# Two layer norms worked out from the variance of the norm before them, and layer 2's weights loaded during its norm

### Which function is being tuned?

```python
def _layernorm(x, axis=-1, eps=1e-05):
    m = jnp.mean(x, axis=axis, keepdims=True)
    v = jnp.var(x, axis=axis, keepdims=True)
    return (x - m) / jnp.sqrt(v + eps)

xn = _layernorm(x); x = x + L0_attn(xn) + L0_ffn(xn)
xn = _layernorm(x); x = x + L1_attn(xn) + L1_ffn(xn)   # L1_attn: _ln(xn, eps 1e-6) * scale + bias first
xn = _layernorm(x); x = x + L2_attn(xn) + L2_ffn(xn)   # sliding window + latents; token-shift gated ffn
xn = _layernorm(x); x = x + L3_attn(xn) + L3_ffn(xn)   # L3_ffn: layer_norm(xn, eps 1e-12) * nw + nb first
```

### Which lines change?

`layernorm` gets an argument `again`: a second destination with its own eps, scale and bias, computed in the same stage from the same centred values and the same variance. The second norms of blocks 1 and 3 become this. All twelve weight loads of layer 2 are issued on SyncE's queue during the norm in front of it, into tiles that live longer, and its four load stages go.

```diff
-def layernorm(nc, m, src, dst, eps, width=P, scale=None, bias=None, after=None, loads=()):
+def layernorm(nc, m, src, dst, eps, width=P, scale=None, bias=None, after=None, loads=(), again=None):
...
+            dst2, eps2, scale2, bias2 = again
+            work2 = own.enter_context(sbuf(nc, "ln_work_again", [P, TOK]))
+            epst2 = own.enter_context(sbuf(nc, "ln_eps_again", [P, 1]))
...
                     act.activation(work[w, cs(c)], work[w, cs(c)], ACT.Exp, scale=-0.5).then_inc(inverted, 1)
+                    if again is not None:
+                        act.activation(work2[w, cs(c)], var[w, c, :], ACT.Ln, bias=epst2[w, :], scale=1.0 + eps2)\
+                           .then_inc(logged_again, 1)
+                        act.wait_ge(logged_again, c + 1)
+                        act.activation(work2[w, cs(c)], work2[w, cs(c)], ACT.Exp, scale=-0.5).then_inc(inverted_again, 1)
...
+                if again is not None:
+                    dve.memset(epst2[:], eps * eps2).then_inc(eps_set, 1)
...
+                    if again is not None:
+                        dve.wait_ge(inverted_again, c + 1)
+                        dve.tensor_tensor(dst2[w, cs(c)], cen[w, cs(c)], work2[w, cs(c)], ALU.mult).then_inc(normed_again, 1)
+                        dve.wait_ge(normed_again, c + 1)
+                        dve.tensor_scalar(dst2[w, cs(c)], dst2[w, cs(c)], scale2, bias2, ALU.mult, ALU.add)\
+                           .then_inc(scaled_again, 1)
...
-        layernorm(nc, m, m.xn, y, 1e-12, scale=m.col("L3_ffn_attn_nw"), bias=m.col("L3_ffn_attn_nb"),
+        layernorm(nc, m, m.x, m.xn, LN_EPS, again=(y, 1e-12, m.col("L3_ffn_attn_nw"), m.col("L3_ffn_attn_nb")),
...
-        layernorm(nc, m, m.xn, y, 1e-6, scale=m.col("L1_attn_ln1_scale"), bias=m.col("L1_attn_ln1_bias"), loads=loads)
+        layernorm(nc, m, m.x, m.xn, LN_EPS, loads=loads,
+                  again=(y, 1e-6, m.col("L1_attn_ln1_scale"), m.col("L1_attn_ln1_bias")))
...
-        load_all(nc, [(w[:, 0, :], inp["L2_ffn_W_r"]), (w[:, 1, :], inp["L2_ffn_W_k"]), (w[:, 2, :], inp["L2_ffn_W_v"])])
...
-        load_all(nc, [(wv[:], inp["L2_attn_wv"])])
...
-        load_all(nc, [(wg[:, 0, :], inp["L2_attn_wgq"]), (wg[:, 1, :], inp["L2_attn_wgq"]),
-                      (wg[:, 2, :], inp["L2_attn_wgk"]), (wg[:, 3, :], inp["L2_attn_wgv"])])
...
-        load_all(nc, [(w[:, 0, :], inp["L2_attn_wq"]), (w[:, 1, :], inp["L2_attn_wk"]), (w[:, 2, :], inp["L2_attn_w_out"]),
-                      (wr[:], inp["L2_attn_r_out_w"])])
+        r.wv, r.wg = sb("w_v", [P, P]), sb("w_latent", [P, 4, LAT])
+        layernorm(nc, m, m.x, m.xn, LN_EPS,
+                  loads=[(w[:, 0, :], inp["L2_attn_wq"]), (w[:, 1, :], inp["L2_attn_wk"]), (w[:, 2, :], inp["L2_attn_w_out"]),
+                         (wr[:], inp["L2_attn_r_out_w"]), (r.wv[:], inp["L2_attn_wv"]),
+                         (r.wg[:, 0, :], inp["L2_attn_wgq"]), (r.wg[:, 1, :], inp["L2_attn_wgq"]),
+                         (r.wg[:, 2, :], inp["L2_attn_wgk"]), (r.wg[:, 3, :], inp["L2_attn_wgv"])]
+                  + [(w_ffn[:, i, :], inp["L2_ffn_W_" + n]) for i, n in enumerate("rkv")])
...
-        for branches in ((layer0,), (layer1_attention, layer1_ffn), (layer2_attention, layer2_ffn)):
-
-            layernorm(nc, m, m.x, m.xn, LN_EPS)
-            for branch in branches:
-                branch(nc, m, inp)
+        layernorm(nc, m, m.x, m.xn, LN_EPS)
+        for branch in (layer0, layer1_attention, layer1_ffn, layer2):
+            branch(nc, m, inp)
...
-        layernorm(nc, m, m.x, m.xn, LN_EPS)
         layer3_moe(nc, m, inp, r)
```

More of the change, by code:

```diff
@@ L247, in layernorm @@
         epst = own.enter_context(sbuf(nc, "ln_eps", [P, 1]))
+        if again is not None:
+            dst2, eps2, scale2, bias2 = again
+            work2 = own.enter_context(sbuf(nc, "ln_work_again", [P, TOK]))
+            epst2 = own.enter_context(sbuf(nc, "ln_eps_again", [P, 1]))
         with stage(nc, "eps_set", "mean_ready", "centered", "squared", "var_ready", "logged", "inverted", "normed",
-                   "scaled", "activated", "loaded") as (
+                   "scaled", "activated", "loaded", "logged_again", "inverted_again", "normed_again", "scaled_again") as (
                 block, eps_set, mean_ready, centered, squared, var_ready, logged, inverted, normed, scaled, activated,
-                loaded):
+                loaded, logged_again, inverted_again, normed_again, scaled_again):
             @block.sync
@@ L269, in _ @@
                 act.preload_act_table_set(LN_EXP)
-                act.wait_ge(eps_set, 1)
+                act.wait_ge(eps_set, 1 if again is None else 2)
                 for c in range(NCH):
@@ L1767, in _, with layer2_ffn @@
                                              in1=m.x[:, cs(c)], op0=ALU.add, op1=ALU.add).then_inc(added, 1)
-def layer2_ffn(nc, m, inp):
+def layer2_ffn(nc, m, w):
     with ExitStack() as own:
         sb = lambda name, shape: own.enter_context(sbuf(nc, name, shape))
-        w, wt = sb("w_rkv", [P, 3, P]), sb("w_rkv_T", [P, 3, P])
+        wt = sb("w_rkv_T", [P, 3, P])
         om = sb("one_less_mu", [P, 2])
@@ L1866, in l2_window @@
         mask0 = sb("first_mask", [P, 2, KW])
-        wv = sb("w_v", [P, P])
+        wv = r.wv
         qm = sb("q_masked", [P, 2, 2, 4, WIN])
@@ L2106, in l2_latent @@
         sb = lambda name, shape: own.enter_context(sbuf(nc, name, shape))
-        wg = sb("w_latent", [P, 4, LD])
+        wg = r.wg
         pool2 = sb("pooled", [P, 2, NL])
@@ L2307, in _, with layer2, layer2_attention @@
                 back(NT - 1, 1)
-def layer2_attention(nc, m, inp):
+def layer2(nc, m, inp):
+    with sbuf(nc, "w_rkv", [P, 3, P]) as w_ffn:
+        layer2_attention(nc, m, inp, w_ffn)
+        layer2_ffn(nc, m, w_ffn)
+def layer2_attention(nc, m, inp, w_ffn):
     with ExitStack() as own:
```

### What did one profiled run look like?

How to read it: one execution, slowest core, us unless ns; L and a number is a source line. 1 busy time by engine, 2 the same in 40 slices (tenths; PEclk the granted TensorE clock), 3 DMA queues, 4 the chain that set the end, 5 groups by cost and what they waited for, 6 DMA issues and landing times. The chain is left out here.

```text
span 2188.5 us, 33555 instructions
## 1 busy us (share of the span) xinstructions
PE 1770.6 (81%) x10687; PEld 1132.2 (52%) x10687; DVE 1416.3 (65%) x2100; ACT 1231.0 (56%) x2080; POOL 1133.9 (52%) x1025
## 2 busy tenths in 40 slices
PE   5637999995777457577887999989999999999968
PEld 2414777785643146463463455555555555555544
DVE  2475777761351668684416888878887878888831
ACT  3264333343243636433535877777777777777743
POOL 1053555425000066421113788878787878888860
PEclk7577999996688789898899999999999999999979
DMA  1212222221000000000411899999999999999970
GB/s 27 61 36 71 78 78 78 78 61 39 7 11 8 4 2 0 3 1 4 123 38 29 146 160 152 158 154 163 153 163 157 158 163 159 158 163 160 168 138 20
DMA packets 630959, 193.09 MB, mean 88 GB/s; under 512 B 591553, under 2 KB 622034, under 8 KB 630814
## 3 DMA queue, kind: packets, MB, share of 16 engines
q1 hardware_dynamic: 621062, 167.25, 43.5%
q0 software_dynamic: 8224, 23.51, 3.5%
q10 hardware_dynamic: 1528, 0.37, 0.1%
HBM read 36.90 MB, written 12.48 MB: 23 GB/s over the span
## 5 line engine op out<-in xcount | busy, mean ns | idle before, releaser
L2847 DVE TENSOR_REDUCE half_max<-scores 128x1 f32<-128x1024 f32 x512 | 613.9, 1219 | 127.0 <-PE scores L2676 119.6
L2593 POOL TENSOR_TENSOR p_low<-p,p_high 128x2048 f16<-128x2048 f32 (+15 forms) x256 | 576.2, 2251 | 147.4 <-ACT p_high L2777 134.5
L2762 ACT ACTIVATE p<-scores,exp_bias 128x1024 f32<-128x1024 f32 (+7 forms) x384 | 317.5, 861 | 82.2 <-DVE exp_bias L2852 80.6
L2676 PE MATMUL scores<-k_high,q_pair 128*128 128x512 f16 x1024 | 306.1, 380 | 69.5 <-ACT p L2762 51.7
L2777 ACT ACTIVATE p_high<-p 128x2048 f16<-128x2048 f32 (+15 forms) x256 | 282.5, 1104 | 41.3 <-DMA pT_high<-p_high 36.0
L2676 PE MATMUL scores<-k_low,q_pair 128*128 128x512 f16 x1024 | 305.8, 380 | 0.0
L2696 PEld LDWEIGHTS scores<-v_pair,pT_high 128*128 128x128 f16 x2176 | 152.3, 99 | 102.7 <-issue 68.5
L2696 PE MATMUL scores<-v_pair,pT_low 128*128 128x129 f16 x2176 | 186.4, 222 | 9.2 <-DMA pT_low<-p_low 9.1
L2696 PE MATMUL scores<-v_pair,pT_high 128*128 128x129 f16 x2176 | 188.7, 222 | 3.6 <-DMA pT_high<-p_high 2.9
L2696 PEld LDWEIGHTS scores<-v_pair,pT_low 128*128 128x128 f16 x2176 | 147.8, 99 | 43.3 <-DMA pT_low<-p_low 12.1
L2676 PEld LDWEIGHTS scores<-k_low,q_pair 128*128 128x128 f16 x1024 | 99.8, 97 | 122.8 <-issue 2.2
(11 more groups left out here) (486 smaller groups left out, 3320.7 us busy)
## 6 DMA issues: line engine op xcount, KB each, us to landing
pT_high<-p_high SPq DMA_TRANSPOSE x256, 3.6
pT_low<-p_low SPq DMA_TRANSPOSE x256, 3.8
slots<-zero_row SPq DMA_DIRECT2D x1, 3036.0 KB, 14.4
slot_rows<-slots SPq DMA_DIRECT2D x23, 132.0 KB, 2.4
slots_out<-expert_out SPq DMA_DIRECT2D x23, 128.0 KB, 1.8
w_up<-in_L_ffn_inter_w_dram SPq DMA_DIRECT2D x1, 2048.0 KB
dispatched<-moe_rows SPq DMA_DIRECT2D x1, 1024.0 KB
slot_rows<-dispatched SPq DMA_DIRECT2D x4, 256.0 KB, 3.9
```

The source lines that it names most:

```text
L2593: pool.tensor_tensor(flat(pl[:, buf, b0:b0 + n, :]), flat(p32[:, buf, b0:b0 + n, :]), flat(ph[:, buf, b0:b0 + n, :]), ALU.subtract).then_i ...
L2676: mm = pe.matmul(ps[:, b.start + i, :], q, k[:, par, cs(2 * half + i)], start=start, stop=not start)
L2762: act.activation(flat(p32[:, buf, b0 + first:b0 + first + w, :]), flat(ps[:, banks(p, half), :])[:, 0:w * P], ACT.Exp, bias=bias[:, p:p + ...
L2847: dve.tensor_reduce(mx[:, p % 2, half:half + 1], flat(ps[:, b[half], :]), AX.X, ALU.max, negate=True)\
```

### How fast was the old version?

| what | value |
|---|---|
| median of 3 runs | 2175.07 us (2172.19 to 2177.26) |
| profiled execution | 2190.24 us, span 2188.5 us, mean granted TensorE clock 0.911 |
| busy share PE / DVE / ACT / POOL | 81% / 65% / 56% / 52% |
| two norm stages of block 1, start of first to start of next stage's work | 596.14 to 622.38 us |
| two norm stages of block 3, the same | 1035.38 to 1062.99 us |
| load stage 1 of layer 2, first issue to next stage's first work | 755.84 to 759.30 us |
| load stage 2 | 769.76 to 773.61 us |
| load stage 3 | 910.09 to 913.40 us |
| load stage 4 | 1011.16 to 1014.30 us |
| last multiply of layer 2's norm | 754.41 us, 0.69 us long; the norm's first work at 744.33 us |

### Did it help?

Run time went down by 1.1%.

The changed kernel takes 2148.8 us (2146.58 to 2150.39, 4 runs) against 2173.63 us for the kernel before (2168.95 to 2177.26, 4 runs): a ratio of 0.9892, 95% interval 0.9875 to 0.9908, so 24.8 us less, between 20 and 27. Three of the four runs of the kernel before are those of "Time and profile before". In three later sessions it took 2168.32 to 2169.76 us, against which 2148.8 is 20 to 21 us less, so 24.8 is rather at the high end. The sum of the prediction was 31.8 us.

The account below looks back on a forecast made before the run. Stage borders were taken to bound the kernel: all engines meet at a barrier, so a removed stage gives back its whole length. Gains of 9.2 + 8.9 + 13.7 = 31.8 us from 2175, with a 0.8 us allowance, gave 2144 us, range 2137 to 2152.

Parts of the forecast that it names:

- The sum of the prediction: Both merged norms and layer 2's load stages together: 9.2 + 8.9 + 13.7 = 31.8 us of 2175, 1.5%.
- The merged norms: Blocks 1 and 3: merging the second norm into the first gives 9.2 us and 8.9 us.
- The step from the first logarithm to the next stage's work: Merged norms: ScalarE's two logarithm-exponential pairs take 2.48 us a chunk, hiding VectorE; with the 2.0 us tail, 12.0 us.
- the mean phase in front: Mean matmuls before the norm's first logarithm: length taken over unchanged from one trace, 3.67 us in block 1.
- an allowance for TensorE's clock behind the merged norms: Behind the merged norms: 0.8 us allowed for TensorE's clock, making the forecast 2144 us instead of 2143.2.
- The load stages: Layer 2: four load stages of 3.5, 3.9, 3.3 and 3.1 us go, one border stays in each place; 13.7 us together.
- Twelve loads on one queue: Norm before layer 2: at some 0.45 us each, all issued 5.5 us after its start; the norm does not grow.
- The step that failed: After the changed stretches: nothing following overlaps them, and block 3's long attention only starts earlier; no time given back.
- The strongest case against the forecast: Block 3's attention: moved buffers and code make steps 4% slower, costing 40 us, about 2183 us; slower by over 0.2%: chance 0.02.

### Why was the prediction right, and its sum too high?

**Main cause.** The kernel is faster because two norm stages and four load stages are gone, and every stage here lies on the path, since all engines meet at its end. With the attention of block 3 left out of both kernels, the change took 1167.56 us to 1134.91 us: 32.6 us, and in the traces of the full kernels the part in front of the attention is 32.6 us shorter as well. With the attention, the gain was 24.8 us at first and 17.1 us when timed again. So 8 to 16 us are given back from the attention on, although the diff does not touch it.

**The merged norms.** The step from the first logarithm to the next stage's work, two pairs of logarithm and exponential a chunk and the same tail, was to take 12.0 us and took 12.1 in both places. The forecast gains were 9.2 and 8.9 us, and the traces gave 7.5 and 7.9. The term that was mis-sized is the mean phase in front, taken over unchanged from one trace. In block 1 the eight mean matmuls took 3.67 us in the trace before, at a granted clock of 1.00, and 5.37 us after, at 0.68: there the granted clock is 0.50 from 576.2 to 579.2 us and 1.00 from 580.2 to 581.4 us, so part of them ran at half the clock. That is not the change. Where the kernel before got idle instructions in block 3 alone, its code up to here is the same, and it shows the slower number. The kernel before, TensorE's timeline, 596 to 600 us:

```profile
596.18 3.67 PE L262 MATMUL ln_mean<-x_features,mean_w 128*128 128x512 f32 x8 [2.24 <-PEq L1221]
```

The same with idle instructions in block 3, 575 to 580 us, at a granted clock of 0.68:

```profile
575.01 5.37 PE L262 MATMUL ln_mean<-x_features,mean_w 128*128 128x512 f32 x8 [2.24 <-PEq L1221]
```

So with the same code up to there, two traces have different numbers of matmuls at the lower clock. The four other traces with two norms in block 1 have 27.0 us there and not 26.2, so against them the merging gives 8.2 us.

The forecast of 2144 us is 0.8 us above what the sum gives, 2175 less 31.8, which is 2143.2. The 0.8 us were an allowance for TensorE's clock behind the merged norms, and no run shows them; what the traces show of the clock is the 1.7 us between 3.67 and 5.37 us for the eight mean matmuls.

**The load stages.** 13.7 us were predicted. From the last work of a stage to the first of the next the traces have 4.2, 4.6, 4.1 and 4.2 us before and 0.8, 0.7, 0.8 and 0.7 after, so the four places give 3.4, 3.9, 3.3 and 3.5, together 14.1 us. Twelve loads on one queue were out 5.8 us after the norm's start, and the norm kept its 10.8 us, as forecast.

**The step that failed.** "Nothing that follows overlaps these stretches, and the long attention of block 3 only starts earlier" took the attention's time as fixed. It isn't. Each half of the change alone showed it: moving only the loads took 14.1 us out of the trace of layer 2 and made the kernel 3.6 us faster; merging only the norms took 15.4 us out and made it 4.0 us faster. The range held because it was wide enough for this, and not because the prediction allowed for it.

**What lengthens it.** The strongest case against the forecast was that moved buffers and code slow the attention by 40 us. What came is 8 to 16 us, and the runs speak for moved code without settling it. For it: with the kernel before left as it was and only idle instructions added at its start, it took 16.5 us more (ratio 1.0069, 1.0053 to 1.0084), of which 7.5 us are TensorE's first work starting later; with idle instructions right in front of the attention it took 12.7 us more, 4.0 of them their own time. So some 9 us are left in each. Against it: idle instructions at the start of the changed kernel, which put the attention's code back to where it stood before, changed nothing, 2150.70 against 2151.19 us. In between: the same numbers of idle instructions right in front of the attention gave 2144.86 us, 3.7 us of their own time included, which is 24.9 us less than the kernel before, against 24.8 and 17.1 us without them. The 95% intervals of these three ratios overlap (0.9875 to 0.9905, 0.9875 to 0.9908 and 0.9898 to 0.9938), so a gain from the restored positions is likely, not shown.

Over the nine traces of whole kernels one wait follows the attention's length: VectorE, which takes the maximum of the scores, waits for TensorE's scores. A wait that looks like the cause in one trace, TensorE waiting for the transposed low halves of the probabilities, does not follow it. The kernel before, waits from 1188 to 2124 us:

```profile
DVE half_max L2847 <- PE scores L2676: 119.6, 163, 2.7
PE scores L2696 <- DMA pT_low<-p_low: 9.1, 10, 2.7
```

The changed kernel, 1137 to 2080 us:

```profile
DVE half_max L2873 <- PE scores L2702: 126.1, 182, 3.4
PE scores L2722 <- DMA pT_low<-p_low: 18.7, 20, 2.0
```

The changed kernel with the attention's positions restored right in front of it, 1139 to 2080 us:

```profile
DVE half_max L2888 <- PE scores L2717: 121.6, 168, 3.4
PE scores L2737 <- DMA pT_low<-p_low: 9.1, 12, 1.3
```

The kernel that only merges the norms, 1154 to 2098 us; from block 3's first down product to the end (the last stretch) its trace is 9.2 us longer than that of the kernel before:

```profile
DVE half_max L2865 <- PE scores L2694: 128.7, 171, 3.3
PE scores L2714 <- DMA pT_low<-p_low: 6.9, 10, 1.9
```

The second trace of the changed kernel, with the longest last stretch of all, 1080.8 us, has 130.1 us in the first of these rows and 11.8 in the second. So the extra time shows as scores that come later, spread over many steps; what makes them late is not in these rows.

**What stays open.** Which engine's positions would matter was not separated, and whether the buffers moved was not tested. Even with the positions restored, some 3 to 4 us are unaccounted for: the last stretch is 1071.14 us in the trace against 1068.55 before, and the gain of 24.9 us and the 3.7 us of padding leave 4.0 of the 32.6. In the kernel before with idle instructions right in front of the attention, the extra time was in executions that left no trace; the one traced has a last stretch of 1067.1 us. That the program's loading is the link is argued, not shown: in every trace TensorE stands still for 2.2 to 3.7 us each time the attention's loop starts over, 114 to 120 us apart. The kernel before, TensorE's timeline in that stretch:

```profile
1660.48 0.69 PE L2676 MATMUL scores<-k_high,q_pair 128*128 128x512 f16 x2 [2.73 <-issue]
...
1775.70 0.60 PE L2676 MATMUL scores<-k_high,q_pair 128*128 128x512 f16 x2 [2.83 <-issue]
...
1890.86 0.60 PE L2676 MATMUL scores<-k_high,q_pair 128*128 128x512 f16 x2 [2.78 <-issue]
```

The DMA view of the kernel before, 1657.3 to 1660.5 us, 1772.4 to 1775.7 us and 1887.6 to 1890.9 us, has one packet of instructions, of 16 KB, at each of these stands:

```profile
q8 instruction: 1, 0.02, 1.9%
...
q8 instruction: 1, 0.02, 1.8%
...
q8 instruction: 1, 0.02, 2.1%
```

So instructions are loaded where TensorE stands at the loop's start; but the stand is there at much the same length in all these kernels, so by itself it does not explain the difference.

### What carries over to other kernels?

In a kernel like this one, a stage that lies between two barriers of all engines is worth its whole length: four such stages were forecast at 13.7 us and gave 14.1. The part of a merged stage that one engine fills could be read off that engine to 0.1 us; the matmuls in front of it moved with TensorE's granted clock, 3.67 or 5.37 us. Size the gain of such a change on the stages it touches, and then allow for a long stage behind it whose instructions move: here it gave back 8 to 16 us of 2170, 0.4 to 0.7%. Before a difference under 1% is put down to an edit, time a control in which idle instructions move the code, and take their own time off, as the trace shows it: here such controls cost 13 and 17 us, 4 and 7 of them their own.

### What did the runs show of the hardware that was not expected?

Idle instructions added to the kernel before cost some 9 us more than their own time, wherever the two runs had them, as told above. And one profiled execution had a chain of eight steps, seven of them with a wait for a signal that the profile ascribes to none of the kernel's instructions ("remote") and that grew from 2.3 to 10.4 us and then stopped at once. They made the chain 31.6 us longer. The kernel before, VectorE's timeline, around 540 us:

```profile
543.14 0.17 DVE L1093 TENSOR_TENSOR T<-u_product,r_Z 128x8 f32<-128x8 f32 x1 [6.92 <-remote]
...
553.66 0.17 DVE L1093 TENSOR_TENSOR T<-u_product,r_Z 128x8 f32<-128x8 f32 x1 [10.36 <-remote]
```

Up to there the stage agreed with that of the changed kernel to 0.03 us at each of 41 steps, so a span of one profiled execution should be set against another only stretch by stretch.
